# Sums over d moved to GpSimd, more dummies and an earlier contraction in a DLRM tower on eight cores

## What was changed

The three sums over d go from VectorE (`tensor_reduce`) to GpSimd, as additions of halves into a new tile `partial`, together with the move of one half of the partitions that ScalarE made. The dummies between the two selections are 20 in place of 12. `contract(0)` is issued directly behind the second turning; acc has four rotating banks (`bank_of`), so that layer 0 of side A has its bank there, and the places of some selections and waits change with it. Every slot of x0rep is loaded by two DMAs of 512 columns (2 KB a packet) in place of one of 1024.

```diff
-WARM_UPS, WARM_FIELDS, WARM_ROWS = 5, 3, 12
+WARM_UPS, WARM_FIELDS, WARM_ROWS = 5, 3, 20
-RING, POOL_RING, ACCS = 6, 4, 3
+RING, POOL_RING, ACCS = 6, 4, 4
+def bank_of(n):
+    return (n + 2) % ACCS
-SUM_AT = {(3, 8): 0, (4, 8): 1, (5, 7): 2}
-JOIN_AT = {(4, 2): 0, (5, 2): 1, (5, 5): 2}
+SUM_AT = {(3, 1): 0, (5, 1): 1, (5, 5): 2}
...
 # SyncE
-                src = bass.AP(x0_rows[k], (side * HALF + table) * COPIES * WIDE,
-                              [[WIDE, QUADS * COPIES], [0, Q // COPIES], [1, WIDE]])
-                sp.dma_start(x0rep[:, side, slot, :], src).then_inc(x0_in[side][slot], 16)
+                for c in range(BLOCKS):
+                    src = bass.AP(x0_rows[k], (side * HALF + table) * COPIES * WIDE + c * COLS,
+                                  [[WIDE, QUADS * COPIES], [0, Q // COPIES], [1, COLS]])
+                    sp.dma_start(x0rep[:, side, slot, c * COLS:(c + 1) * COLS], src).then_inc(x0_in[side][slot], 16)
...
 # GpSimd
-            def join_sums(layer, products):
-                rows = slice(H, P) if layer == 1 else slice(0, H)
+            def fold(dst, one, other, signal=folded):
+                if folds[0]:
+                    pool.wait_ge(folded, folds[0])
+                pool.tensor_add(dst, one, other).then_inc(signal, 1)
+                folds[0] += signal is folded
+            def sum_over_d(layer, products):
+                rows, others = (slice(H, P), slice(0, H)) if layer == 1 else (slice(0, H), slice(H, P))
+                wide = WIDE if layer < 2 else COLS
                 pool.wait_ge(z_pool_ready, products)
+                pool.wait_ge(acc_taken, 2 * layer + (2 if layer < 2 else 1))
+                src = layer_out[:, layer, 0:wide]
+                while wide > 2 * B:
+                    wide //= 2
+                    fold(partial[:, 0:wide], src[:, 0:wide], src[:, wide:2 * wide])
+                    src = partial[:, 0:wide]
+                fold(sums[:, layer, :], src[:, 0:B], src[:, B:2 * B])
+                pool.wait_ge(folded, folds[0])
+                pool.tensor_copy(moved[rows, layer, :], sums[others, layer, :]).then_inc(sums_moved, 1)
                 pool.wait_ge(sums_moved, layer + 1)
                 dst = in01[rows, :] if layer < 2 else in2[rows, :]
-                pool.tensor_add(dst, sums[rows, layer, :], moved[rows, layer, :]).then_inc(joined, 1)
+                fold(dst, sums[rows, layer, :], moved[rows, layer, :], joined)
...
 # TensorE
-            pe.wait_ge(left_out, LEFT_OUT[0, Bs])
+            pe.wait_ge(left_out, LEFT_OUT[0, A])
...
             turn_rows(1)
+            pe.wait_ge(w0_summed, 1)
+            contract(0)
             pe.wait_ge(rows_out, 2)
+            pe.wait_ge(left_out, LEFT_OUT[0, Bs])
             select(SHIFT_R, 1, (A, in_xk[0]), (Bs, in_xk[1]))
-            pe.wait_ge(z_ready, Z0_COUNT[0, EE])
-            select(PICK_R, 1, (A, high_acc))
             pe.wait_ge(z_ready, Z0_COUNT[1, EE])
+            select(PICK_R, 1, (A, low_acc))
...
-            select_both((A, SHIFT_R2, high_acc), (Bs, PICK_R, in_xk[1]))
-            pe.wait_ge(w0_summed, 1)
-            contract(0)
+            select_both((A, SHIFT_R2, low_acc), (Bs, PICK_R, in_xk[1]))
             contract(1)
...
 # ScalarE
-            def move_sums(layer):
-                src, dst = (slice(0, H), slice(H, P)) if layer == 1 else (slice(H, P), slice(0, H))
-                act.wait_ge(summed, layer + 1)
-                act.activation(moved[dst, layer, :], sums[src, layer, :], ACT.Copy).then_inc(sums_moved, 1)
...
 # VectorE
-            def sum_over_d(layer):
-                wide = WIDE if layer < 2 else COLS
-                dve.wait_ge(acc_taken, 2 * layer + (2 if layer < 2 else 1))
-                dve.tensor_reduce(sums[:, layer, :], layer_out[:, layer, 0:wide].rearrange("p (d b) -> p b d", b=B),
-                                  AX_X, ALU.add).then_inc(summed, 1)
...
-                if (n, done[n]) in SUM_AT:
-                    sum_over_d(SUM_AT[n, done[n]])
```

More of the change, by code:

```diff
@@ L86 @@
 COPIES = 4
-IN_HALVES = (0, 3)
-def parts_of(side, slot):
-    return BLOCKS if side == A and slot in IN_HALVES else 1
+AHEAD = (0, 3)
 TILES = SLOTS * TURNS
@@ L216, in build @@
         sums = sb("sums", [P, len(w_sb) + 1, B])
+        partial = sb("partial", [P, COLS])
         moved = sb("moved", [P, len(w_sb), B])
@@ L225, in build @@
         xk = stack.enter_context(nc.psum_tensor("xk", [P, TURNS, WIDE], F32))
[L226 to L230, removed]
+        acc = stack.enter_context(nc.psum_tensor("acc", [P, ACCS, COLS], F32))
+        in_xk = [xk[:, turn, :].rearrange("p (k c) -> p k c", c=COLS) for turn in range(TURNS)]
+        turned_rows = [acc[:, 2, :], in_xk[0][:, 0, :]]
+        low_acc, high_acc = acc[:, 0:2, :], acc[:, 2:4, :]
+        right0 = {(A, EE): high_acc, (Bs, EE): low_acc, (A, ER1): in_xk[0], (A, RR): in_xk[0], (A, ER2): low_acc}
         number_banks = [xk[:, t // BLOCKS, t % BLOCKS * COLS:(t % BLOCKS + 1) * COLS] for t in range(BANKS)] + [acc[:, 2, :]]
@@ L249, in pick_bank @@
             if q == 0 and table < FIRST_HALF:
-                return acc[:, ACCS, :]
+                return acc[:, ACCS - 1, :]
             return number_banks[q - 2] if q in (2, 3) else acc[:, q % 2, :]
@@ L297, in build @@
         acc_taken = sem("acc_taken")
-        summed = sem("summed")
+        folded = sem("folded")
         sums_moved = sem("sums_moved")
@@ L344, in load_slot @@
                 sp.wait_ge(rows_saved[k][side], 16 * BLOCKS)
-                src = bass.AP(x0_rows[k], (side * HALF + table) * COPIES * WIDE,
-                              [[WIDE, QUADS * COPIES], [0, Q // COPIES], [1, WIDE]])
-                sp.dma_start(x0rep[:, side, slot, :], src).then_inc(x0_in[side][slot], 16)
-            def load_halves(slot):
-                sp.wait_ge(rows_saved[0][A], 16 * BLOCKS)
                 for c in range(BLOCKS):
-                    src = bass.AP(x0_rows[0], slot * QUADS * COPIES * WIDE + c * COLS,
+                    src = bass.AP(x0_rows[k], (side * HALF + table) * COPIES * WIDE + c * COLS,
                                   [[WIDE, QUADS * COPIES], [0, Q // COPIES], [1, COLS]])
-                    sp.dma_start(x0rep[:, A, slot, c * COLS:(c + 1) * COLS], src).then_inc(x0_in[A][slot], 16)
+                    sp.dma_start(x0rep[:, side, slot, c * COLS:(c + 1) * COLS], src).then_inc(x0_in[side][slot], 16)
             save_rows(0, A)
-            for slot in IN_HALVES:
-                load_halves(slot)
+            for slot in AHEAD:
+                load_slot(A, slot)
             sp.wait_ge(gathered[1], 16 * len(GATHERS[1]))
@@ L424, in _ @@
                 pool.tensor_mul(z_pool[:, count - 1, :], left0[:, LEFT_HALF[tile], Bs, :], right_b).then_inc(z_pool_ready, 1)
-            def join_sums(layer, products):
-                rows = slice(H, P) if layer == 1 else slice(0, H)
-                pool.wait_ge(z_pool_ready, products)
+            folds = [0]
+            def fold(dst, one, other, signal=folded):
[6 more added lines that the diff above has]
+                wide = WIDE if layer < 2 else COLS
+                pool.wait_ge(z_pool_ready, products)
+                pool.wait_ge(acc_taken, 2 * layer + (2 if layer < 2 else 1))
[7 more added lines that the diff above has]
+                pool.tensor_copy(moved[rows, layer, :], sums[others, layer, :]).then_inc(sums_moved, 1)
                 pool.wait_ge(sums_moved, layer + 1)
                 dst = in01[rows, :] if layer < 2 else in2[rows, :]
-                pool.tensor_add(dst, sums[rows, layer, :], moved[rows, layer, :]).then_inc(joined, 1)
+                fold(dst, sums[rows, layer, :], moved[rows, layer, :], joined)
                 pool.wait_ge(joined, layer + 1)
@@ L439, in _ @@
                 count = POOL_COUNT[k]
-                pool.wait_ge(x0_in[side][slot], 16 * parts_of(side, slot))
+                pool.wait_ge(x0_in[side][slot], 16 * BLOCKS)
                 pool.wait_ge(xk_copied, n - 1)
@@ L447, in _ @@
                 own = count - POOL_COUNT[min(j for j in POOL_STEPS if STEPS[j][0] == n)] + 1
-                if (n, own) in JOIN_AT:
-                    join_sums(JOIN_AT[n, own], count)
+                if (n, own) in SUM_AT:
+                    sum_over_d(SUM_AT[n, own], count)
         @block.tensor
@@ L495, in select @@
                         rows = slice((side * BLOCKS + c) * M, (side * BLOCKS + c + 1) * M)
-                        op = pe.matmul(dst[:, c * COLS:(c + 1) * COLS], picks[rows, what, :], rows_sb[rows, k, :],
+                        op = pe.matmul(dst[:, c, :], picks[rows, what, :], rows_sb[rows, k, :],
                                        start=True, stop=True)
@@ L504, in select_both @@
                         rows = slice((side * BLOCKS + c) * M, (side * BLOCKS + c + 1) * M)
-                        op = pe.matmul(dst[:, c * COLS:(c + 1) * COLS], picks[rows, what, :], rows_sb[rows, 1, :],
```

(52 more changed lines are left out.)

## The program it belongs to

```python
e = jnp.stack([tbl_m[ids[:, m]] for m in range(32)], axis=1)     # (1024, 32, 16)
xk = e
for W in (W0, W1, W2):                                           # (32, 32 or 64, 64)
    xk = relu(einsum('bmd,bhd,mhk->bkd', e, xk, W))
    outs.append(sum(xk, axis=2))                                 # over d
h = concatenate(outs + [dense_ctx], axis=1)                      # 208
y = relu(relu(h @ W_top1 + b_top1) @ W_top2 + b_top2) @ W_top3
```

## Where the time went without the edit

| what | value |
|---|---|
| median of 3 runs | 110.03 us (109.97 to 110.27) |
| the profiled execution | 110.06 us, span of its slowest core 108.3 us |
| spans of cores 0 to 7 | 105.5, 103.7, 102.4, 107.0, 101.9, 108.3, 105.0, 106.1 us |
| mean granted clock of cores 0 to 7 | 0.968, 1.000, 1.000, 0.968, 1.000, 0.953, 0.967, 0.968 |
| busy on core 5 | TensorE 98.2, VectorE 81.8, GpSimd 69.4, ScalarE 46.3 us |
| contractions of z (L533) | idle before them 2.2 us, ended by VectorE's products |
| core 5, 22.0 to 28.0 us | TensorE busy 3.18 us, clock 0.68 |
| core 5, 28.0 to 34.6 us | TensorE busy 6.60 us, clock 0.51 |
| core 5, 46.4 to 66.4 us | TensorE busy 19.98, VectorE 19.21, GpSimd 19.90 us, clock 1.00, 254 GB/s |
| core 5, 66.4 to 86.0 us | TensorE busy 18.27, VectorE 18.82, GpSimd 16.09 us |

### Its profile

One profiled execution on the slowest core, in us unless ns is written; L12 is line 12 of the kernel. 1 busy time (PEld: TensorE's weight loads), 2 busy tenths in 40 slices (PEclk: granted clock), 3 DMA queues, 4 the chain that ended last, 5 costly groups with the idle time before them and its releaser, 6 DMA issues.

```text
span 108.3 us, 1350 instructions; the slowest of 8 cores (101.9 to 108.3 us)
## 1 busy us (share of the span) xinstructions
PE 98.2 (91%) x471; PEld 40.6 (37%) x471; DVE 81.8 (76%) x101; ACT 46.3 (43%) x68; POOL 69.4 (64%) x50
## 2 busy tenths in 40 slices
PE   4699999907999999989999999898997998999992
PEld 1299953304222324223333333232331332332880
DVE  4697999240444099999997999997999979995221
ACT  3139046002333099891099901399600691010131
POOL 4476378513261729999999999999995009990000
PEclk9999999995556999999999999999999999999999
DMA  1999306579998899999999999000000000000000
GB/s 33 171 254 300 123 6 76 39 209 213 263 267 144 229 242 245 244 248 244 245 241 250 256 296 214 3 3 0 0 6 0 0 0 0 0 0 0 0 6 0
DMA packets 6457, 13.72 MB, mean 127 GB/s; under 512 B 1553, under 2 KB 2530, under 8 KB 6450
## 3 DMA queue, kind: packets, MB, share of 16 engines
q1 hardware_dynamic: 5778, 12.78, 49.0%
q10 hardware_dynamic: 288, 0.75, 3.0%
q0 software_dynamic: 384, 0.10, 1.4%
HBM read 12.58 MB, written 1.05 MB: 126 GB/s over the span
## 4 chain that ended last, share of the span: by engine, by line
PE 58%; DVE 12%; ACT 10%; issue 7%; DMA 6%; POOL 5%; DVEq 0%; ACTq 0%
PE acc L533 38%; DVE z L941 9%; ACT xk L726 5%; POOL large_rows L407 5%; DMA large_rows<-tbl,idx 4%; PE acc L480 3%; DMA idx<-ids 3%; ACT xk_copy L741 2%; PE xk L496 2%; PE acc L505 2%; PE acc L515 2%; PE xk L462 2%; PE acc L634 2%; PE acc L496 2%; PE xk L480 2%
## 5 line engine op out<-in xcount | busy, mean ns | idle before, releaser
L941 DVE TENSOR_TENSOR z<-xk,x0rep 128x1024 f32<-128x1024 f32 x44 | 50.5, 1216 | 2.4 <-ACT xk L726 2.4
L533 PE MATMUL acc<-z,w_sb 128*64 128x512 f32 x196 | 47.7, 601 | 2.2 <-DVE z L941 2.2
L445 POOL TENSOR_TENSOR z_pool<-x0rep,xk_copy 128x1024 f32<-128x1024 f32 x20 | 46.8, 2371 | 0.3
L533 PEld LDWEIGHTS acc<-z,w_sb 128*64 128x64 f32 x196 | 13.4, 138 | 33.5 <-issue 18.8
L533 PE MATMUL acc<-z_pool,w_sb 128*64 128x512 f32 x92 | 23.5, 592 | 0.0
L726 ACT ACTIVATE xk<-xk_copy 32x1024 f32<-32x1024 f32 x14 | 14.3, 1019 | 14.5 <-DVE z L941 14.2
L407 POOL DMA_INDIRECT large_rows<-tbl,idx x12 | 11.5, 962 | 7.2 <-issue 2.7
L424 POOL TENSOR_TENSOR z_pool<-hots_and_lines 128x1024 f32<-128x1024 f32 x3 | 7.1, 2359 | 8.1 <-ACT hots_and_lines L696 4.8
L533 PEld LDWEIGHTS acc<-z_pool,w_sb 128*64 128x64 f32 x92 | 6.7, 137 | 13.0 <-issue 11.0
L741 ACT ACTIVATE xk_copy<-acc 64x512 f32<-64x512 f32 x16 | 9.4, 590 | 0.4 <-PE acc L533 0.2
L455 PE MATMUL acc<-ident_b 128*128 128x512 bf16 x23 | 6.7, 434 | 1.4 <-DVE ident_b L796 1.4
(11 more groups left out here) (86 smaller groups left out, 74.9 us busy)
## 6 DMA issues: line engine op xcount, KB each, us to landing
x0rep<-x_rows SPq DMA_DIRECT2D x14, 512.0 KB, 12.4
w_sb<-w SPq DMA_DIRECT2D x2, 512.0 KB, 16.1
x_rows<-rows_sb SPq DMA_DIRECT2D x8, 128.0 KB, 4.1
x0rep<-x_rows SPq DMA_DIRECT2D x4, 256.0 KB, 4.9
wt_sb<-wt SPq DMA_DIRECT2D x1, 512.0 KB, 17.9
hots_and_lines<-lines ACTq DMA_DIRECT2D x1, 480.0 KB, 7.6
hots_and_lines<-lines SPq DMA_DIRECT2D x1, 480.0 KB, 8.6
hots_and_lines<-lines ACTq DMA_DIRECT2D x1, 256.0 KB, 3.4
```

Of the source, the lines that this page charges most:

```text
L445: pool.tensor_mul(z_pool[:, (count - 1) % POOL_RING, :], x0rep[:, side, slot, :], xk_copy[:, side, :]).then_inc(z_pool_ready, 1)
L533: op = pe.matmul(bank[c * H:(c + 1) * H, :], weights, src[:, c * COLS:(c + 1) * COLS], start=first, stop=last)
L941: dve.tensor_mul(z[:, place_in_ring % RING, :], xk[:, turn, :], x0rep[:, side, slot, :]).then_inc(z_ready, 1)
```

## Timing with the edit

The kernel now needs 4.0% less time.

| | before | after |
|---|---|---|
| median (lowest to highest) | 110.15 us (109.97 to 110.52), 4 runs | 105.41 us (105.36 to 106.11), 4 runs |
| ratio to before | | 0.9597, 95% interval 0.9529 to 0.9665 |
| the profiled execution, span of its slowest core | 110.06 us, 108.3 us | 105.40 us, 103.5 us |
| spans of cores 0 to 7 | 101.9 to 108.3 us | 101.6, 100.7, 101.8, 101.3, 103.0, 103.0, 103.1, 103.5 us |
| cores with clock 1.00 | 3 of 8 | 8 of 8 |

The account below looks back on a forecast made before the run. The prediction took the long contraction loop as bound by TensorE, with VectorE hardly faster. It summed 110.0 - 4.1 - 0.7 - 0.5 = 104.7 us, and put 105.0 us as likeliest since some core may lose clock, between 103.0 and 108.8.

Parts of the forecast that it names:

- The clock is held: Before the second turning: eight more dummies fill most of core 5's 2.52 us TensorE gap, so it keeps its clock.
- the 2.2 us forecast: Before the second turning: eight more dummies at 0.27 us each fill some 2.2 us of core 5's 2.52 us gap.
- What a fallen clock costs a core: Second turning to selection: 13.41 us on core 5 against 9.26 us on core 4, so about 4.1 us.
- What that is worth in the time: Whole kernel: the 4.1 us lost on core 5, which sets the end, was subtracted in full from 110.0 us.
- No product in this loop waited for a load: Long contraction loop: the reason given for pricing the smaller packets at nothing.
- The contraction in the wait behind the turning: Behind the second turning: the contraction issued there falls into the 0.69 us wait for rows_sb, worth about 0.7 us.
- The sums, 0.5 us net: Long contraction loop: at most 1 us gained from VectorE's three sums, less perhaps 0.5 us taken back by GpSimd.
- the gross gain: Long loop: VectorE loses three sums of 1.66 us; TensorE idles only 2.2 us for it, so at most 1 us.
- What GpSimd takes back: Long loop: the added sums eat GpSimd's lead of some 3 us and take back perhaps 0.5 us.
- one sum: On GpSimd: halvings, a copy and the join, estimated at 3.3 us for each of two layers, about 2 us for the third.
- 7 us in one place: Slower case, slower given 0.07: clock falls anyway and GpSimd's sums, 7 us in all, take twice as long; 112 us.
- The packets, priced at nothing: Loads of x0rep in the long loop: smaller packets gain nothing, as no product there waited for a load.

## Looking back

### Why the time came out near the forecast although its parts did not

The forecast was 105.0 us, from gains of 4.1 us for TensorE's clock, 0.7 us for the earlier contraction, 0.5 us for the sums and nothing for the packets. Measured were 105.41 us, a ratio of 0.9597 (0.9529 to 0.9665), and 0.9534 in a second series. The main cause is that TensorE's clock no longer falls on the cores that set the end: the additional dummies alone brought 1.4 and 2.5%, where all the changes together brought 4.0 and 4.7%. About as much again comes from the other parts, above all from the loop, through the sums moved off VectorE and, less surely, the smaller loads.

- **The clock is held: right.** Before, TensorE stood idle for 1.1 to 2.5 us ahead of the second turning on six cores, and on five of these the granted clock went from full to half (0.51 on core 5 in the stretch from 28.0 to 34.6 us). In 34 of 35 executions of the kernel before, timed beside the experiments, the core that ended last was one whose clock had fallen. With 20 dummies all eight cores kept 1.00 in all ten timed executions of the kernel after. With 12 dummies in the otherwise changed kernel clocks fell again in every execution, and it took 107.33 us. The eight dummies fill less than the 2.2 us forecast: 20 of them take 4.49 us and 12 took 2.76 us, so eight take 1.73 us. Where the gathers land early they also hold the turning up, by about 1.1 us on the slowest core.
- **What a fallen clock costs a core: right for the slowest.** 4.1 us were forecast from two cores of the trace; the same steps took 12.82 us on a core whose clock fell and 8.66 us on one whose clock held, 4.2 us. Other cores lost less: with a mean clock of 0.968 over the whole execution the steps took 12.2 us before, against 9.26 us.
- **What that is worth in the time: the step that failed.** The forecast took the 4.1 us of the slowest core for 4.1 us of the kernel's time. With the dummies alone the time fell by only 1.4 and 2.5% in two series, 1.5 to 2.7 us. With that core out of the way the next one sets the end, and it stood close: cores that kept their clock ended at 106.0 and 107.1 us in the two profiled executions with the dummies alone. Behind the last selection they needed 72.8 and 73.4 us, where the slowest core before needed 70.8 us, because they come to side B early and wait for the loads of x0rep there: GpSimd waited 5.3 and 5.5 us for one, and on the first of them TensorE stood 1.96 us around it. "No product in this loop waited for a load" was true of the core looked at, the latest one; on cores 0, 1, 2, 3 and 7 of the same execution GpSimd waited 1.4 to 4.3 us for a load.
- **The contraction in the wait behind the turning, 0.7 us: mis-sized.** On the slowest core the stretch became 8.68 us in place of the 9.26 us of an undisturbed core before, so about 0.6 us are saved where it acts; with the contraction put back it took 9.29 us. In the time, with it put back, 0.25 us were lost, within the uncertainty.
- **The sums, 0.5 us net: mis-sized.** With the sums put back on VectorE the kernel took 106.77 us at a ratio of 0.9726, so moving them is worth 1.3 to 1.9%, about 1.4 to 2.1 us, with intervals that overlap. The step that failed is the gross gain: it was limited to 1 us since TensorE's idle time for VectorE was 2.2 us in all, but from start to start TensorE lost 1.84 us over the last 44 us to these sums, of which the idle column showed 1.03 us. What GpSimd takes back was near the mark, 0.5 us forecast against an estimated 0.4 us, and so was one sum, 3.3 us against 3.56 us. It is that small because the first sum lies where GpSimd waits for a load when it has no sum to do. The three sums with their waits take about 9.3 us of GpSimd's time on the slowest core, where the forecast's own estimates make 8.6 us and it named 7 us in one place.
- **The packets, priced at nothing: probably missed.** With 4 KB again the ratio rose from 0.9597 and 0.9534 to 0.9775 and 0.9645; in the kernel before with 20 dummies, 2 KB brought it from 0.9753 to 0.9715. The sign is the same in all, but the intervals overlap; the size is open between 0.4 and 1.8%, and so is the reason.

So the total was met in part by luck: a clock gain counted too high stood against a loop gain counted too low.

The Trainium skill, on the page "TensorE: Matmul & The Clock Gate", section "Wait — 56ns, not 53.3ns?", puts back-to-back matmuls of 512 columns at 215.7 ns at the full clock. The trace agrees: in the kernel after, the chain of waits holds 172 of them without a break in 37.13 us, 215.9 ns each. So in the second half of the loop TensorE is the limit.

The Trainium skill's page "DMA: Bandwidth & Descriptors", section "Measured (HBM→SBUF, 128 partitions, SWDGE, issued from GpSimd)", advises DMAs of 1 MiB or more for three quarters of the peak rate. Here, from SyncE, halving the loads of x0rep from 512 to 256 KB cost no rate: 254 GB/s before (core 5, 46.4 to 66.4 us) and 264 GB/s after (core 7, 41.3 to 58.8 us). No run here loads x0rep in pieces of 1 MiB.

### What to carry to other kernels

- With several cores the time is a maximum: a gain on the slowest core ends where the next one stands, so before pricing it read the same stretch on the cores that are already undisturbed, which can show the next limit at work (here the loads, on two of the three cores that had kept their clock).
- Measure what a wait costs a chain of matmuls from start to start against the undisturbed spacing, not by the idle column.
- A stretch that is held back by one engine hides transfers; whatever speeds it up has to be checked against when these land. Work that is moved into such a wait costs little: a sum of 3.56 us cost about 0.4 us here.

### What had not been expected of the hardware

How long TensorE idled did not by itself tell whether the clock fell. Core 4 before kept full clock after 1.55 and 0.69 us; core 0 of the same execution (mean clock 0.968) lost it after 1.13 and 0.69 us. Its timeline of TensorE:

```profile
22.60 0.72 PE L487 MATMUL xk<-ident_f,to_turn 128*128 128x128 f32 x4 [1.13 <-POOL to_turn L413]
24.00 1.60 PE L496 MATMUL xk<-rows_sb,picks 32*128 32x512 f32 x8 [0.69 <-ACT rows_sb L678]
```

The selection of eight matmuls took 1.60 us there, where it takes 1.14 us at full clock.
